# The main loop of a byte-level language tower in a new order: experts in quads, a separate step for the gating

## The chip, the cores and the metric

One NeuronCore of a Trainium2 chip runs the whole program in one launch. The time is device microseconds of that core. Engines: PE (TensorE) multiplies matrices, DVE (VectorE) and ACT (ScalarE) read its results from PSUM and work on them, POOL (GpSimd) sees SBUF only, SP (SyncE) issues most DMAs. They run side by side and wait for each other by semaphores. Each executes its own instructions in program order, so an instruction that waits holds back all behind it on its engine.

## The reference

The input is 64 sequences of 128 byte values. A tower of three layers, model width 64:

- token layer: Fourier features, a linear layer to 128, layer norm, GELU, a linear layer back to 64;
- mixer (a state-space block) on the layer norm of h: projections to z (256), x (256), B and C (64 each) and dt (4 heads); a causal convolution of width 4 and SiLU on x, B, C; then per head `y = (C B^T * decay) (x dt) + x D`, gating `y * silu(z)`, RMS norm over 256, a projection to 64, added to h. The decay is the exponential of differences of running sums of `A dt`; it is done here on whole sequences of 128 instead of chunks of 64;
- experts on the layer norm of h: eight experts, hidden width 256, ReLU; the two with the highest gate scores are weighted by a softmax of their scores:

```
gate_scores = x Wg^T + bg;  top 2, softmax -> combine (one weight per expert, mostly 0)
out = sum_e combine[e] * (relu(x W1[e]^T + b1[e]) W2[e]^T + b2[e]);  h = h + out
```

All eight experts are computed for all tokens.

## The kernel before

The work is cut into 16 groups (NG) of 4 sequences (512 token positions). After a stage of setup and tokens (22 steps, until about 115 us of the span) comes the main loop, which is a software pipeline. The program of each engine has a function `lstep(k, slot)` that holds its share of step k; `stretch` writes out the first and the last steps and puts the ones between into a hardware loop. Nothing plans the order: it is written out by hand in `lstep`, and every hand-over is an explicit `wait_ge`. Inside one step, group m = k is in the mixer's first half, o = k-1 in its second half (squares, output projection, addition to h), f = k-2 in the experts, and r = k-3 is summed and stored. There are 19 steps: f runs from step 2 to step 17.

Mixer, group m: `project_x(i)`, `project_z(i)`, `project_bc` (L1158 to L1191) write PSUM banks, ACT takes SiLU of them; DVE forms the exponents (L936), ACT the exponentials (L664), PE the products C B (L1269), DVE multiplies the two (`mix`, L947), POOL adds D on the diagonal (`skip`, L538), PE applies the result to x (L1323), DVE gates it (L958). Group o: ACT squares (L675), POOL adds halves (L562), PE sums over channels (L1280), DVE scales (L1027), POOL raises to -1/2 (L565), PE projects (L1290), DVE multiplies by the norm and adds to h (L1037, L1041), POOL squares h (L571), DVE reduces (L1048, L1050), POOL raises to -1/2 (L576), DVE writes u2, twice side by side (L1057).

Experts, group f: PE transposes u2 (L1222), DVE writes it as float16: the rounded value in rows 0 to 63 and what is left of it in rows 64 to 127 of one tile u2T (L965, L967). PE forms the gate scores (L1235); DVE picks the top two, exchanges an exponential with POOL (L557) and builds the weights (L973 to L1011); PE transposes them (L1257), ACT copies them (L690), SP writes them to DRAM and reads them back spread over 64 partitions each (L454, L459). Meanwhile the hidden layer goes in 16 chunks q of 128 hidden units (NQ): `up(q)` is two matmuls over all 128 rows, with the high and the low half of the weights, into bank 4 or 5; a ReLU by ACT or, for q in DVE_TURNS (1, 3, 5, 7, 9), by DVE moves it to one of four buffers; `down(q)` (float32) adds it to rows 0 to 63 or 64 to 127 of bank 6 or 7. After 4 chunks `weigh` (L922) multiplies by the weights. POOL adds the four products (L546, L554), PE adds the two halves (L1307), DVE adds h (L1064), SP stores. The order on PE is up, up, down, down, up, up, ..., with the mixer's matmuls between.

## Time and profile before

| | us |
|---|---|
| median of 3 runs (lowest, highest) | 630.64 (629.23, 632.5) |
| the profiled execution's own time | 632.82 |
| its span in the trace | 630.9 |
| busy: PE, DVE, ACT, POOL | 542.0, 513.3, 319.5, 299.7 |

The profile's page names for the costliest groups a line of the kernel, an engine, the operation, what it writes and reads, how often, and the mean time of one. The busy share per slice of the span shows PE and DVE at 8 or 9 tenths from about 155 us to 600 us. PE's instructions overlap in the pipeline, so a matmul's own duration says less than the distance between the starts of two that follow each other. The granted clock of PE is given as a share of 2.4 GHz; it is 1.00 or 0.50.

### The profile page before, as it was taken

What the parts mean: (1) busy time and instruction counts of PE and PEld (TensorE: products, weight loads), DVE (VectorE), ACT (ScalarE), POOL (GpSimd) and SP (SyncE); (2) the same over time, 40 slices, a digit from 0 to 9 for tenths busy, and PEclk for the clock granted to TensorE, in tenths of its full rate; (3) what the DMA queues carried; (4) which work ended last, traced back from release to release, by engine and by line L of the source; (5) the groups of instructions that cost most, each with busy time, mean ns of one, the idle gap of its engine ahead of it and who ended that gap; (6) DMA issues with size and microseconds to landing.
All of it is one profiled execution on the core that took longest, in us unless ns stands there. A gap on an engine that the chain in (4) does not pass through costs nothing.

```text
span 630.9 us, 12287 instructions
## 1 busy us (share of the span) xinstructions
PE 542.0 (86%) x3426; PEld 298.0 (47%) x3426; DVE 513.3 (81%) x1409; ACT 319.5 (51%) x574; POOL 299.7 (47%) x273
## 2 busy tenths in 40 slices
PE   0387774667999999999999999999999999998987
PEld 0155553446554545454545455464545454543424
DVE  1689998677798889898988888898989898988452
ACT  0345584452746465555455556556464656552322
POOL 3968886035263535363535445362636353635220
PEclk9999997666999999999999999999999999998998
DMA  5501111301224140404040404042332314030221
GB/s 115 116 9 27 33 27 34 117 38 59 61 79 98 47 118 26 132 13 134 8 134 8 134 9 133 25 119 47 101 64 78 99 44 134 8 68 9 69 50 43
DMA packets 37264, 42.11 MB, mean 67 GB/s; under 512 B 25395, under 2 KB 26358, under 8 KB 35062
## 3 DMA queue, kind: packets, MB, share of 16 engines
q1 hardware_dynamic: 30550, 39.96, 23.7%
q10 hardware_dynamic: 6688, 1.83, 1.8%
q8 instruction: 13, 0.21, 0.1%
q14 instruction: 13, 0.11, 0.1%
HBM read 37.20 MB, written 2.49 MB: 63 GB/s over the span
## 4 chain that ended last, share of the span: by engine, by line
PE 51%; DVE 21%; issue 12%; POOL 6%; DMA 4%; ACT 3%; DVEq 1%; SPq 1%; POOLq 0%; ACTq 0%
PE bank L1214 16%; PE bank L1200 12%; PE bank L1323 4%; PE bank L1290 4%; PE bank L1307 3%; DMA share<-share_dram 3%; PE bank L1269 2%; PE bank L1280 2%; DVE dec L936 2%; POOL inv L484 2%; DVE prod L922 2%; PE bank L1170 2%; DVE u2T L965 2%; DVE hid L912 2%; PE bank L1257 2%
## 5 line engine op out<-in xcount | busy, mean ns | idle before, releaser
L643 ACT ACTIVATE hid<-bank,eb 128x512 f32<-128x512 f32 x176 | 115.1, 682 | 97.5 <-PE bank L1200 97.1
L1214 PE MATMUL bank<-hid,ew 128*64 128x512 f32 x512 | 137.4, 619 | 2.0 <-DVE prod L922 1.4
L1200 PE MATMUL bank<-u2T,ew_hi 128*128 128x512 f16 x256 | 98.6, 385 | 6.3 <-DVE hid L912 4.8
L538 POOL TENSOR_TENSOR dec<-dec,dskip_eye 128x512 f32<-128x512 f32 x64 | 80.4, 1269 | 45.9 <-DVE dec L947 45.8
L1200 PE MATMUL bank<-u2T,ew_lo 128*128 128x512 f16 x256 | 97.9, 382 | 0.0
L912 DVE TENSOR_SCALAR hid<-bank,eb 128x512 f32<-128x512 f32 x80 | 59.8, 747 | 35.3 <-PE bank L1200 35.3
L936 DVE SCALAR_TENSOR_TENSOR dec<-csb,cs,mask 128x128 f32<-128x128 f32 x256 | 82.1, 389 | 5.1 <-DVE score L973 4.2
L565 POOL TENSOR_TENSOR yrstd<-yvar,mhalf 128x4 f32<-128x4 f32 x16 | 16.3, 1017 | 130.4 <-DVE yvar L1027 130.4
L947 DVE SCALAR_TENSOR_TENSOR dec<-dec,dt,bank 128x128 f32<-128x128 f32 x256 | 69.8, 340 | 4.9 <-ACT dec L664 3.3
L1200 PEld LDWEIGHTS bank<-u2T,ew_hi 128*128 128x128 f16 x256 | 25.8, 101 | 68.3 <-ACT hid L643 36.9
L1214 PEld LDWEIGHTS bank<-hid,ew 128*64 128x64 f32 x512 | 28.9, 135 | 59.5 <-issue 46.4
L922 DVE SCALAR_TENSOR_TENSOR prod<-bank,eb,share 128x512 f32<-128x512 f32 x64 | 47.5, 744 | 9.7 <-DMA share<-share_dram 7.0
L651 ACT ACTIVATE xs<-bank 128x512 f32<-128x512 f32 x32 | 19.1, 598 | 66.4 <-PE bank L1170 66.4
L1323 PE MATMUL bank<-dec,xs 128*64 128x128 f32 x512 | 36.8, 289 | 9.2 <-POOL dec L538 9.2
L1170 PE MATMUL bank<-wc_hi,ut_parts 128*128 128x256 f16 x256 | 42.6, 290 | 1.8 <-DMA ut_pair<-ut_parts 1.8
L546 POOL TENSOR_TENSOR prod<-prod 128x512 f32<-128x512 f32 x30 | 42.8, 1428 | 1.4
L1323 PEld LDWEIGHTS bank<-dec,xs 128*64 128x64 f32 x512 | 34.3, 145 | 16.1 <-issue 9.0
L554 POOL TENSOR_TENSOR acc<-prod 128x512 f32<-128x512 f32 x15 | 19.0, 1265 | 43.2 <-DVE prod L922 43.2
L664 ACT ACTIVATE dec<-dec 128x512 f32<-128x512 f32 x64 | 35.0, 617 | 0.2
L1290 PE MATMUL bank<-wo,yg 128*128 128x128 f32 x256 | 34.1, 289 | 0.0
L1089 PE MATMUL bank<-wsc,shift_sb 97*128 97x512 f32 x32 | 21.7, 767 | 13.4 <-POOL wsc L497 13.3
L1057 DVE TENSOR_TENSOR u<-h,rstd 128x512 f32<-128x512 f32 x16 | 25.5, 1591 | 9.2 <-POOL rstd L576 9.2
(175 smaller groups left out, 1029.7 us busy)
## 6 DMA issues: line engine op xcount, KB each, us to landing
csb<-cs_dram SPq DMA_DIRECT2D x16, 1024.0 KB, 5.7
share<-share_dram SPq DMA_DIRECT2D x32, 512.0 KB, 5.9
ut_pair<-ut_parts SPq DMA_DIRECT2D x32, 64.0 KB, 2.5
out_tower<-res SPq DMA_DIRECT2D x16, 128.0 KB, 2.0
dec<-in_ew1T ACTq DMA_DIRECT2D x2, 512.0 KB, 9.1
prod<-in_convT SPq DMA_DIRECT2D x1, 768.0 KB, 12.6
ew<-in_ew2T ACTq DMA_DIRECT2D x1, 512.0 KB, 15.1
csb<-in_winT SPq DMA_DIRECT2D x2, 161.0 KB, 7.0
```

The lines of the kernel that those rows point to most:

```text
L538: pool.tensor_tensor(dec[:, b], dec[:, b], dskip_eye[:, :, :], ALU.add).then_inc(skip_ready, 1)
L546: pool.tensor_tensor(prod[:, 0, :], prod[:, 0, :], prod[:, p, :], ALU.add) \
L643: act.activation(hid[:, q % 4, :], bank[4 + q % 2][:, :], ACT.Relu, bias=eb1[:, half(q):half(q) + 1]) \
L912: dve.tensor_scalar(hid[:, q % 4, :], bank[4 + q % 2][:, :], eb1[:, half(q):half(q) + 1], 0.0, ALU.add, ALU.max).then_inc(hid_dve, 1)
L922: dve.scalar_tensor_tensor(prod[:, p, :], down_bank(f + 2, p)[:, :], eb2[:, p:p + 1], share[:, p, :], ALU.add, ALU.mult).then_inc(prod_rea ...
L936: ins = dve.scalar_tensor_tensor(dec[:, b, i, :], csb[:, col, :], cs[:, bass.ds(m * (GB * NH) + col, 1)], mask[:, :], ALU.subtract, ALU.min)
L947: ins = dve.scalar_tensor_tensor(dec[:, b, i, :], dec[:, b, i, :], dt[:, bass.ds(m * (GB * NH) + (b * NH + i), 1)], bank[1][:, b * T:(b + ...
L1170: ins = pe.matmul(bank[2 * i][:, j * DI:(j + 1) * DI], u[:, seq, c0:c0 + T], w_[:, 0:DI], start=(n == 0), stop=(n == len(conv_parts) - 1))
L1200: ins = pe.matmul(bank[4 + q % 2][:, :], w_[:, half(q) * 128:(half(q) + 1) * 128], u2T[:, :], start=(n == 0), stop=(n == 1))
L1214: pe.matmul(down_bank(k, p)[e * D:(e + 1) * D, :], ew2[:, half(q), :], hid[:, q % 4, :], start=(j == 0), stop=(j == 1)).then_inc(down_done, 1)
L1290: ins = pe.matmul(bank[0][:, j * 2 * D:(j + 1) * 2 * D], yg[:, i, j * T:(j + 1) * T], wo[:, i].rearrange("p i d -> p (i d)"), start=(i == ...
L1323: ins = pe.matmul(bank[2 + i][hh * HD:(hh + 1) * HD, j * T:(j + 1) * T], xs[:, slot, j, 2 * i + hh, :], dec[:, j, 2 * i + hh, :], start=Tr ...
```

## The change

- One more pipeline step: gating gets group g = k-2, the experts f = k-3, the result r = k-4. There are 20 steps; experts run from step 3 to step 18. u2 as float16 is kept twice (`slot`), in two tiles u2hi and u2lo, each with both copies in its two row halves.
- `up` works in row halves: of a pair of chunks one uses rows 0 to 63 and the other rows 64 to 127 of weights and data. Three matmuls a chunk (high high, high low, low high) in place of two, four banks (4 to 7).
- Order on PE: four chunks up, other work, four chunks down (one bank, 3).
- x, z, squares, output projection and the second half of L1323 take turns in bank 0; B and C, u2, scores, result, weights and the first half of L1323 take turns in bank 2; the C B products have bank 1.
- DVE takes 4 ReLUs (3, 7, 11, 15), ACT 12. u2 is written by ACT (four activations of 128x128). Norm and addition to h are one instruction per sequence instead of two for all.
- SP asks for the running sums of the next group as soon as the exponents of this one are formed. DVE's loop body holds two steps.

```diff
-        L_LEAD, L_STEPS = 4, NG + 3
+        L_LEAD, L_END, L_STEPS = 6, NG, NG + 4
...
+                if live(m) and not at(k, NG - 1):
+                    sp_.wait_ge(exponent_ready, (m + 1) * GB)
+                    load_sums(m + 1)
...
+                if live(g):
+                    sp_.wait_ge(combT_ready, g + 1)
+                    if after(g, 1):
...
+                    if after(g, 1):
+                        sp_.wait_ge(prod_ready, NP * g)
+                    sp_.wait_ge(share_saved, 16 * g + 16)
...
+                if live(g):
+                    pool.wait_ge(var3_ready, g + 1)
+                    pool.tensor_tensor(rstd3[:, :], var3[:, :], mhalf[:, :], ALU.pow).then_inc(rstd3_ready, 1)
+                skip(0)
+                skip(1)
+                add_pair(1)
+                if live(g):
+                    pool.wait_ge(gap_ready, g + 1)
                     pool.tensor_tensor(egap[:, :], euler[:, :], gap[:, :], ALU.pow).then_inc(egap_ready, 1)
                 if live(o):
...
+                skip(2)
+                add_pair(2)
+                skip(3)
                 if live(o):
                     pool.wait_ge(yvar_ready, o + 1)
                     pool.tensor_tensor(yrstd[:, :], yvar[:, :], mhalf[:, :], ALU.pow).then_inc(yrstd_ready, 1)
...
+                if live(f) and not at(k, NG + 2):
+                    pool.wait_ge(prod_ready, NP * f + NP)
+                    pool.wait_ge(acc_sum, (NP - 1) * f + (NP - 2))
+                    if after(f, 1):
+                        pool.wait_ge(out_ps, f)
+                    pool.tensor_tensor(acc[:, :], prod[:, 0, :], prod[:, NP - 1, :], ALU.add).then_inc(acc_sum, 1)
...
+                        act.activation(hid[:, q % 4, :], bank[4 + q % 4][:, :], ACT.Relu,
...
+                relu(0)
+                relu(1)
+                relu(2)
+                if after(m, 2) and live(m):
+                    act.wait_ge(y_ps, 2 * m - 2)
+                silu_x(0)
+                if live(g):
+                    act.wait_ge(rstd3_ready, g + 1)
+                    if after(g, 1):
+                        act.wait_ge(u2T_ps, g)
+                    for b in range(GB):
+                        ins = act.activation(u2[:, b], h[:, g, b, 1, None, :].to_broadcast([128, 2, D]), ACT.Copy,
+                                             scale=rstd3[:, b:b + 1])
+                    ins.then_inc(u2_ready, 1)
                 if live(m):
...
+                    act.wait_ge(bc_ps, m + 1)
+                    if after(m, 1):
+                        act.wait_ge(g_ps, m)
+                    act.activation(bT[:, :], bank[2][0:NS, :], ACT.Silu,
+                                   scale=1.0 / WSCALE).then_inc(bc_ready, 1)
...
+                decay(0)
+                relu(4)
+                relu(5)
+                relu(6)
+                for b in range(1, GB):
+                    decay(b)
...
+                silu_x(1)
+                relu(8)
+                relu(9)
+                relu(10)
+                if live(m) and after(m, 1):
+                    act.wait_ge(yg_ready, 2 * m)
+                silu_z(0)
                 if live(o):
...
                     act.activation(ysq[:, :, :], yg[:, :, :], ACT.Square).then_inc(ysq_ready, 1)
...
                 relu(12)
                 relu(13)
+                silu_z(1)
                 relu(14)
-                relu(15)
-            stretch(act, lstep, L_LEAD, 2, NG, L_STEPS)
+                if live(g):
+                    act.wait_ge(combT_ps, g + 1)
+                    if after(g, 1):
+                        act.wait_ge(share_saved, 16 * g)
+                    act.activation(combT[:, :], bank[2][0:E, :], ACT.Copy).then_inc(combT_ready, 1)
...
+                        dve.scalar_tensor_tensor(prod[:, p, :], bank[3][:, :], eb2[:, p:p + 1],
                                                  share[:, p, :], ALU.add, ALU.mult).then_inc(prod_ready, 1)
...
+                if live(g):
+                    dve.wait_ge(hsq2_ready, g + 1)
+                    dve.tensor_reduce(ssq3[:, :], hsq2[:, :, :], AX.X, ALU.add).then_inc(ssq3_ready, 1)
+                    dve.wait_ge(ssq3_ready, g + 1)
+                    dve.tensor_scalar(var3[:, :], ssq3[:, :], 1.0 / D, LN_EPS, ALU.mult, ALU.add) \
+                       .then_inc(var3_ready, 1)
+                relu(3)
+                for b in range(GB):
+                    exponents(b)
...
+                weigh(0)
+                relu(7)
+                mix(0)
+                if at(k, 2):
...
+                if live(g):
...
+                    dve.tensor_copy(u2hi[:, slot, :], bank[2][:, :]).then_inc(u2hi_ready, 1)
+                    dve.wait_ge(u2hi_ready, g + 1)
+                    dve.tensor_tensor(u2lo[:, slot, :], bank[2][:, :], u2hi[:, slot, :], ALU.subtract) \
...
+                mix(1)
+                weigh(1)
+                if live(g):
+                    dve.wait_ge(s_ps, g + 1)
+                    dve.scalar_tensor_tensor(score[:, :, :], bank[2][:, 0:GB * E].rearrange("p (b e) -> p b e", b=GB),
...
+                relu(11)
+                if live(g):
                     for b in range(GB):
...
                     dve.tensor_tensor(gap[:, :], top[:, :, 1], top[:, :, 0], ALU.subtract).then_inc(gap_ready, 1)
                     for b in range(GB):
                         ins = dve.max_index(topi[:, b, :], top[:, b, :], score[:, b, :])
...
+                if live(r):
+                    dve.wait_ge(out_ps, r + 1)
...
+                    dve.tensor_tensor(res[:, :, :], bank[2][:, 0:GB * D].rearrange("p (b d) -> p b d", b=GB),
+                                      h[:, r, :, 0, :], ALU.add).then_inc(res_ready, 1)
+                mix(2)
+                weigh(2)
+                if live(g):
+                    dve.wait_ge(gate, 7 * g + 3)
                     dve.tensor_copy(topf[:, :, :], topi[:, :, 0:2]).then_inc(gate, 1)
...
                     dve.tensor_tensor(comb[:, :, :], pick[:, 0], pick[:, 1], ALU.add).then_inc(gate, 1)
...
+                relu(15)
+                mix(3)
...
                 if live(o):
...
+                    dve.tensor_scalar(yvar[:, :], bank[0][:, 0:GB], 1.0 / DI, LN_EPS, ALU.mult, ALU.add) \
                        .then_inc(yvar_ready, 1)
...
+                weigh(3)
                 if live(o):
                     dve.wait_ge(o_ps, o + 1)
                     dve.wait_ge(yrstd_ready, o + 1)
...
+                    for b in range(GB):
+                        hb = h[:, o, b].rearrange("p i d -> p (i d)")
+                        ins = dve.scalar_tensor_tensor(hb, bank[0][:, b * 2 * D:(b + 1) * 2 * D], yrstd[:, b:b + 1],
+                                                       hb, ALU.mult, ALU.add)
+                    ins.then_inc(h2_ready, 1)
                 gate_y(0)
                 gate_y(1)
-            stretch(dve, lstep, L_LEAD, 1, NG, L_STEPS)
+            stretch(dve, lstep, L_LEAD, 2, L_END, L_STEPS)
...
+                    if i == 0 and live(o):
+                        pe.wait_ge(yg_ready, 2 * o + 2)
+                    if i == 1:
+                        pe.wait_ge(xs_ready, 2 * m + 1)
...
+                    if i == 0:
+                        pe.wait_ge(xs_ready, 2 * m + 2)
                     if i == 1:
-                        pe.wait_ge(xs_ready, 2 * m + 2)
+                        pe.wait_ge(zs_ready, 2 * m + 1)
...
+                def products():
+                    pe.wait_ge(bc_ready, 2 * m + 2)
...
+                def turn_u2():
+                    pe.wait_ge(u2_ready, g + 1)
+                    if live(m):
+                        pe.wait_ge(bc_ready, 2 * m + 2)
...
+                def gate_scores():
+                    pe.wait_ge(u2lo_ready, g + 1)
...
+                def turn_shares():
+                    pe.wait_ge(gate, 7 * g + 7)
+                    if live(r):
+                        pe.wait_ge(res_ready, r + 1)
...
+                    for n, (w_, u_) in enumerate(((ew1_hi, u2hi), (ew1_hi, u2lo), (ew1_lo, u2hi))):
+                        for e in range(2):
+                            q, rows = q0 + e, slice(e * D, (e + 1) * D)
+                            if n == 0 and q >= 4:
+                                pe.wait_ge(*hid_done(q - 4, f))
+                            elif n == 0 and after(f, 1):
+                                pe.wait_ge(*hid_done(NQ + q - 4, f - 1))
+                            ins = pe.matmul(bank[4 + q % 4][:, :], w_[rows, half(q) * 128:(half(q) + 1) * 128],
+                                            u_[rows, 1 - slot, :], start=(n == 0), stop=(n == 2))
+                            if n == 2:
+                                ins.then_inc(hid_ps, 1)
...
+                def down(p):
+                    if live(f):
+                        for q in range(4 * p, 4 * p + 4):
+                            e, j = q % 2, (q % 4) // 2
+                            pe.wait_ge(*hid_done(q, f))
+                            if q % 4 == 0 and (p or after(f, 1)):
+                                pe.wait_ge(prod_ready, NP * f + p)
+                            pe.matmul(bank[3][e * D:(e + 1) * D, :], ew2[:, half(q), :], hid[:, q % 4, :],
+                                      start=(j == 0), stop=(j == 1)).then_inc(down_done, 1)
...
+                def mixed(i):
+                    if i == 0 and live(g):
+                        pe.wait_ge(combT_ready, g + 1)
+                    if i == 1 and live(o):
+                        pe.wait_ge(h2_ready, o + 1)
+                    elif i == 1:
+                        pe.wait_ge(zs_ready, 2 * m + 2)
...
+                            ins = pe.matmul(bank[2 - 2 * i][hh * HD:(hh + 1) * HD, j * T:(j + 1) * T],
+                                            xs[:, slot, j, 2 * i + hh, :], dec[:, j, 2 * i + hh, :],
+                                            start=True, stop=True)
+                    ins.then_inc(y_ps, 1)
+                up(0)
                 if live(m):
                     project_x(0)
...
+                    project_bc()
+                down(0)
+                up(1)
                 if live(m):
                     project_x(1)
+                    products()
+                if live(g):
+                    turn_u2()
+                down(1)
+                up(2)
+                if live(g):
+                    gate_scores()
                 if live(m):
+                    project_z(0)
+                if live(r):
+                    result()
+                down(2)
+                up(3)
+                if live(m):
+                    project_z(1)
+                if live(g):
+                    turn_shares()
+                if live(o):
+                    squares()
+                down(3)
+                if live(o):
+                    out_proj()
+                if live(m):
+                    mixed(0)
+                    mixed(1)
+            stretch(pe, lstep, L_LEAD, 2, L_END, L_STEPS)
```

## Rows read from the trace of the kernel before

**Rows 1.** busy time by stretches, each a loop step, last the tail.
```profile
115.93:135.14 19.21, 12.80 (x74) 8.06 (x74) 12.24 (x43) 10.12 (x15) 4.93 (x4) 0.68 0.27 103
135.14:155.16 20.02, 15.38 (x100) 11.59 (x98) 16.99 (x48) 7.76 (x12) 8.90 (x8) 0.76 0.13 53
363.50:393.30 29.80, 28.70 (x188) 15.11 (x186) 26.30 (x75) 16.64 (x26) 14.06 (x13) 1.00 0.28 75
574.09:601.04 26.95, 23.89 (x114) 9.28 (x113) 16.47 (x42) 8.87 (x13) 9.18 (x9) 0.87 0.20 47
601.04:622.10 21.06, 18.04 (x89) 6.07 (x88) 11.06 (x34) 7.70 (x12) 2.28 (x2) 1.00 0.26 58
622.10:630.90 8.80, 5.10 (x34) 4.62 (x32) 1.18 (x2) 0.00 (x0) 0.00 (x0) 0.71 0.10 24
```

**Rows 2.** timeline of PE (start us, us, line): up L1200, down L1214.
```profile
386.67 1.08 PE L1214 MATMUL bank<-hid,ew 128*64 128x512 f32 x4
387.68 0.39 PE L1200 MATMUL bank<-u2T,ew_hi 128*128 128x512 f16 x1
...
388.65 1.08 PE L1214 MATMUL bank<-hid,ew 128*64 128x512 f32 x4
...
391.56 2.07 PE L1214 MATMUL bank<-hid,ew 128*64 128x512 f32 x8
393.32 1.94 PE L1323 MATMUL bank<-dec,xs 128*64 128x128 f32 x31
```

**Rows 3.** timeline of PE: projections, products, squares, output projection.
```profile
365.99 0.60 PE L1170 MATMUL bank<-wc_hi,ut_parts 128*128 128x256 f16 x4
...
367.30 0.38 PE L1180 MATMUL bank<-ut_parts,wz_hi 128*128 x1
...
379.87 1.16 PE L1269 MATMUL bank<-cT,bT 64*128 64x128 f32 x8
380.95 1.05 PE L1280 MATMUL bank<-ones_col,ysum 128*128 128x1 f32 x8
381.87 2.03 PE L1290 MATMUL bank<-wo,yg 128*128 128x128 f32 x16
383.73 0.38 PE L1200 MATMUL bank<-u2T,ew_hi 128*128 128x512 f16 x1
```

**Rows 4.** timeline of DVE, steady step.
```profile
366.30 0.69 DVE L965 CAST u2T<-bank 128x512 f16<-128x512 f32 x1
...
370.87 0.36 DVE L980 MAX8 top<-score 128x8 f32<-128x8 f32 x4
...
371.90 0.73 DVE L912 TENSOR_SCALAR hid<-bank,eb 128x512 f32<-128x512 f32 x1
...
385.46 0.74 DVE L922 SCALAR_TENSOR_TENSOR prod<-bank,eb,share 128x512 f32<-128x512 f32 x1
386.13 1.11 DVE L947 SCALAR_TENSOR_TENSOR dec<-dec,dt,bank 128x128 f32<-128x128 f32 x4
387.16 0.68 DVE L1037 TENSOR_TENSOR hadd<-bank,yrstd 128x512 f32<-128x512 f32 x1
```

**Rows 5.** timeline of DVE: the cast of the chosen numbers.
```profile
372.55 1.25 DVE L992 CAST topf<-topi 128x8 f32<-128x8 uint32 x1
```

**Rows 6.** timeline of POOL at that moment.
```profile
372.49 1.28 POOL L562 TENSOR_TENSOR ysum<-ysq 128x512 f32<-128x512 f32 x1
```

**Rows 7.** timeline of DVE, step 17: that cast, what follows the gating.
```profile
606.42 0.15 DVE L992 CAST topf<-topi 128x8 f32<-128x8 uint32 x1
...
607.66 0.74 DVE L912 TENSOR_SCALAR hid<-bank,eb 128x512 f32<-128x512 f32 x1
```

**Rows 8.** timeline of ACT, first loop step: the softplus logarithm.
```profile
131.66 0.31 ACT L630 ACTIVATE share<-share 128x128 f32<-128x128 f32 x1 [2.08 <-DVE share L863]
```

**Rows 9.** timeline of PE, token stage: an idle stretch.
```profile
96.39 1.82 PE L1098 MATMUL bank<-w2x,gel 128*128 128x128 f32 x8 [2.29 <-ACT gel L610]
```

**Rows 10.** busy time by stretches, after that idle stretch.
```profile
97.00:100.00 3.00, 3.00 (x18) 2.64 (x17) 2.90 (x6) 0.59 (x1) 1.67 (x5) 0.50 0.00 0
```

More of the change, by code:

```diff
@@ L182, in build @@
         u2 = sb("u2", [128, GB, 2, D])
-        u2T = sb("u2T", [128, GT], F16)
+        u2hi = sb("u2hi", [128, 2, GT], F16)
+        u2lo = sb("u2lo", [128, 2, GT], F16)
         score = sb("score", [128, GB, E])
@@ L1223, in lstep @@
                                            ident[:, :])
                     ins.then_inc(u2T_ps, 1)
+                def gate_scores():
+                    pe.wait_ge(u2lo_ready, g + 1)
+                    if at(k, 2):
+                        pe.wait_ge(expert_weights, 2)
+                    for j in range(GB):
+                        for n, u_ in enumerate((u2hi, u2lo)):
+                            ins = pe.matmul(bank[2][:, j * E:(j + 1) * E], u_[:, slot, j * T:(j + 1) * T],
+                                            wg_parts[:, :], start=(n == 0), stop=(n == 1))
+                    ins.then_inc(s_ps, 1)
@@ new lines, in result @@
+                def result():
+                    if at(k, L_STEPS - 1):
+                        parts = [prod[:, p, :] for p in range(NP)]
+                        pe.wait_ge(prod_ready, NP * NG)
+                    else:
+                        parts = [acc[:, :]]
+                        pe.wait_ge(acc_sum, (NP - 1) * (r + 1))
+                    if live(g):
+                        pe.wait_ge(gate, 7 * g + 1)
+                    else:
+                        pe.wait_ge(combT_ready, NG)
+                        pe.wait_ge(res_ready, r)
+                    for j in range(GB):
+                        for n_, part in enumerate(parts):
+                            ins = pe.matmul(bank[2][:, j * D:(j + 1) * D], part[:, j * T:(j + 1) * T],
+                                            pairs[:, :], start=(n_ == 0), stop=(n_ == len(parts) - 1))
+                    ins.then_inc(out_ps, 1)
@@ new lines, in squares, with out_proj @@
+                def squares():
+                    pe.wait_ge(ysum_ready, o + 1)
+                    if live(m):
+                        pe.wait_ge(zs_ready, 2 * m + 2)
+                    for j in range(GB):
+                        ins = pe.matmul(bank[0][:, j:j + 1], ysum[:, j * T:(j + 1) * T], ones[:, :],
+                                        start=True, stop=True)
+                    ins.then_inc(yssq_ps, 1)
+                def out_proj():
+                    pe.wait_ge(yvar_ready, o + 1)
+                    for j in range(GB):
+                        for i in range(2):
+                            ins = pe.matmul(bank[0][:, j * 2 * D:(j + 1) * 2 * D], yg[:, i, j * T:(j + 1) * T],
+                                            wo[:, i].rearrange("p i d -> p (i d)"), start=(i == 0), stop=(i == 1))
+                    ins.then_inc(o_ps, 1)
```

408 lines of the change are left out of this document (101 added, 307 removed).

## The prediction

> **What bounds the kernel now.** I read the busy time by stretches first, then the timelines of one steady step, engine by engine, then the first and last steps. In the steady step, PE is busy 28.70 of 29.80 us at full clock, DVE 26.30, ACT 16.64, POOL 14.06 [rows 1]. Twelve steps repeat that period, so PE bounds the main loop before. The first two steps have no experts (19.21 and 20.02 us, clock 0.68 and 0.76), the next fourteen have everything, then two have no new mixer (26.95 and 21.06 us), then 8.80 us of last sums and store [rows 1]. So what counts is the new period times 13 full steps, plus what the extra step costs at both ends.
>
> **What it saves on PE.** Before, a pair of ups and the change to down takes 0.97 us (387.68 to 388.65), a pair of downs and the change back 1.01 (386.67 to 387.68) [rows 2]. One 512-column pass is thus about 0.22 us; an up pair has four. Two downs run side by side in the two column halves: four of them, followed by another column-half operation, take 1.76 (391.56 to 393.32) [rows 2]. The new up has three passes a chunk. No row shows two row halves side by side. Bounds: fully side by side, 12 matmuls in 6 slots, 1.3 us per quad; one after the other, 2.6. The nearest row is the down in column halves, which do overlap, so I take 1.3. A quad of downs I take at 2.0: 1.76, plus 0.1 and 0.15 for the changes on either side, which are what the pairs show over 0.87 and 0.86. A step then holds 4 x 3.3 = 13.2 us of expert work where it held 7 x 1.98 + 0.97 + 1.76 = 16.6 (one x, C B or output block between them adds nothing). PE work falls from about 28.5 to 25.2 us.
> The Trainium skill ("TensorE: Matmul & The Clock Gate", Part 3) says matmuls in distinct row groups run concurrently, measured 3.07x for four; that would make 1.3 right, and serial 2.6 wrong. No run here shows it yet.
>
> **What now stands in line.** I walk the new step from the start of up(0), t = 0. A hand-over costs about 0.1 to 0.2 us.
> - PE: up(0) 1.3; x(0) 1.31 (365.99 to 367.30, [rows 3]); B and C six passes, 1.3; down(0) 2.0; up(1) 1.3; x(1) 1.31; products 1.08 (379.87 to 380.95, [rows 3]). Products end at 9.6. Their waits are met: the ReLUs of ACT at 0.65 each, SiLU of x and of B, C fit in between.
> - DVE can't do mix(0) before the products: 9.8. By then it has done the exponents and is idle. From there it has one unbroken queue: mix 1.03 (386.13 to 387.16), u2hi and u2lo 0.7 each, mix(1), weigh 0.67 (385.46 to 386.13), score 0.2, ReLU 0.65 (371.90 to 372.55, [rows 4, 5]), top, gap, index 1.03 (370.87 to 371.90), result 0.35, mix(2), weigh(2): 8.1 us, so 17.9. Then topf to comb, 1.24 undisturbed (606.42 to 607.66, [rows 4, 7]): 19.1.
> - But the cast topf takes 1.25 us in the steady step and 0.15 in a late one [rows 5, 7]. It ends at 373.80, when POOL's sum, begun 0.06 us earlier, ends at 373.77 [rows 6]. It is 1.25 in most steps: DVE's SBUF-to-SBUF instruction waits for POOL's whole instruction. Before, the rest of the gating ran after it with POOL idle. Now POOL has skip(2) and add_pair(2), 1.28 each [the size of rows 6], released by mix(2) and weigh(2), the two instructions just before topf. And add_pair(1) stands on POOL when gap comes: gap +0.7. With that mix(2) ends at 18.0, ysum holds POOL until 18.3, the two sums end at 20.8. Either topf or what follows waits for the last, then about 1.1 is left: comb at 21.9. Without any such wait comb would stand at 19.1 and the period at 26.8.
> - Off that chain, PE has finished z(1) at 18.8 (9.6 + transposes 0.5 + down 2.0 + up 1.3 + scores and z 0.7 + result 1.0 + down 2.0 + up 1.3 + z 0.45). It stands about 3 us until comb. The saving of up(2), up(3), down(1), down(2) dies there.
> - PE after comb: transposes 0.45, squares 0.92 (380.95 to 381.87), down(3) 2.0, output projection 1.86 (381.87 to 383.73, [rows 3]): 27.2. DVE's four updates of h, of the size of a mix, with hand-over: 1.2. The second half of L1323 waits for them: half of 1.94, 1.0 [rows 2]. Period 29.4 to 29.7; I take 29.6.
> The Trainium skill ("SBUF — State Buffer", Who interferes with whom) limits this to DVE instructions in a two-port mode or with two SBUF inputs against a POOL instruction that reads SBUF. By that rule mix, weigh, score and ReLU with PSUM operands are free and the gating's small two-input instructions are not; the row of the cast agrees with it, 1.25 us against 0.15.
>
> ACT has one ReLU and four small writes of u2 more (20 of 29 us busy): hidden, its nearest margin is the ReLU of chunk 10 before down(2), 0.3 us; if it is gone, that wait adds to the period one to one. DVE loses a ReLU, u2 and one pass over h, about 3 us, but before mix(0) and around down(3), where it waits for PE. SP: the weights' read-back still waits for weigh(3), then some 7 us; it lands at 4 to 5 in the next step, needed at 7. The running sums start after the exponents, a whole step early. The queues behind these waits hold nothing else urgent.
>
> **The ends.** In the new step 0, ACT's logarithm stands ahead of the second SiLU of x. Before, it waited 2.08 us for DVE, until 131.66 [rows 8], after both SiLUs. Now from about 130: table 1.3, SiLU 0.6, z and SiLU twice in one bank 3.0 at low clock, then both halves of L1323 3.8 and gating 0.7: the next x starts at 139 instead of 135.1. Steps 1 and 2 run the same single-bank chain, at the low clock of such steps [rows 1]: x 2.5, B C 2.3, SiLUs 1.2, table 1.3, exponentials 2.2, table 1.3, SiLU 0.6, z 0.9, SiLU and square 1.9, three POOL sums 3.8 and squares 0.9 in part beside each other (+3), output projection 3.5, h 1.3, L1323 1.9, gating 0.7: 24.6, and 26 with the gating. Experts begin at 139 + 24.6 + 26 = 190, not 155.2. The end: three expert steps without a mixer, each four quads at 3.9 (up 1.3, the first ReLU 0.8, down 1.8) plus the rest, 20, and the last two with 3 us for weights that land late: 20 + 18 + 20 = 58, then 8.8.
>
> **Sum.** 190 + 13 x 29.6 + 58 + 8.8 = 642 of span, against 630.9. The profiled execution's own time was 1.9 above its span: 644. It was 2.2 above the median, so 642 as a median. PE's 3 us of idleness may drop its clock: after 2.29 us idle in the token stage [rows 9] it was 0.50 for some 3 us [rows 10]. Each such drop costs about 1.7 us. I count two: 645. The break-even period is (630.9 - 190 - 58 - 8.8) / 13 = 28.8.
>
> **Rivals.**
> - A, chance 0.2: faster. DVE's gating is not held up, or only by one POOL sum, because POOL falls behind or ahead of it. For it: DVE is free in a late step [rows 7]. Against: mix(2) and weigh(2) release POOL right before it in every step. Period 26.8 to 28.3: 606 to 625. Decides from 28.8 downward.
> - B, 0.2: the clock of PE drops in most steps after the idle stretch. For: rows 9 and 10. Against: full clock in the steady step before [rows 1], though without such idleness. Period 31.2: 663.
> - C, 0.06: row halves don't run side by side. up(0) and up(1) on the chain add 2.6, the last three steps some 15: 13 x 32.2 and 73 at the end, 690.
> - D, 0.1: all is as forecast, but the first steps keep the full clock and the chain is 0.6 shorter: no change, 628 to 634.
> My forecast (635 to 655) has 0.44.
>
> Range 618 to 668; it leaves out the fast half of A, all of C and the slow end of B. About 0.5%, 3 us, is what a measurement can tell from no change. Faster 0.2, same 0.1, slower 0.7.
>
> **What would show it.** Right: starts of up matmuls about 0.11 us apart in the mean (two per slot); a wait of PE for comb at L1257's successor of 2 to 3.5 us in each step; topf or a two-input gating instruction of about 1 us with a POOL sum beside it; steady period 29 to 30; first ReLU of the experts near 190. Wrong: a period below 28.8, PE waiting instead for h, down(2) or z, or experts starting before 180.

## The result and the profile after

The changed kernel takes 675.97 us (median of 4 runs, 674.74 to 683.15), the kernel before 630.43 in the same comparison: a ratio of 1.0742 of the means, 95% interval 1.0661 to 1.0823. All ratios below are of means, all differences of medians. The forecast was 645, range 618 to 668. It is slower, as said, but by 45 us and not by 14.

The profile's page of the changed kernel first: span, busy time, the slices of DVE and of the granted clock, and one queue.

```profile
span 673.2 us, 12493 instructions
...
PE 544.9 (81%) x3682; PEld 303.5 (45%) x3682; DVE 463.1 (69%) x1409; ACT 344.6 (51%) x655; POOL 293.6 (44%) x273
...
DVE  2688987575686868676757867676667667855532
...
PEclk9978986788598989999899979798979899979999
...
q14 instruction: 36, 0.29, 0.2%
```

PE's clock is below 1.0 in many slices of the main loop, where the step before held 1.00 [rows 1]. q14 is a queue that loads instructions: 36 packets, and 13 before.

Busy time by stretches, each one loop step from the first up to the next; the last is the tail. Columns as in [rows 1]: start and end, length, then the busy time of PE, PE's weight loads, DVE, ACT and POOL (with the number of instructions), PE's granted clock, the busy share of the DMA engines, GB/s.

```profile
184.70:215.35 30.65, 27.38 (x197) 13.74 (x196) 22.96 (x73) 18.09 (x30) 13.62 (x12) 0.94 0.18 55
...
276.87:307.94 31.07, 28.33 (x204) 14.86 (x202) 23.14 (x74) 18.09 (x30) 13.62 (x12) 0.95 0.27 74
307.94:340.61 32.67, 29.93 (x204) 16.08 (x203) 23.16 (x74) 18.10 (x30) 13.61 (x12) 0.90 0.27 76
340.61:372.62 32.01, 28.37 (x206) 14.89 (x204) 23.17 (x74) 18.10 (x30) 13.66 (x12) 1.00 0.23 65
372.62:405.30 32.68, 29.94 (x206) 16.08 (x204) 23.16 (x74) 18.09 (x30) 13.62 (x12) 0.90 0.27 77
405.30:440.30 35.00, 31.51 (x205) 16.38 (x204) 23.25 (x74) 18.10 (x30) 13.66 (x12) 0.90 0.22 61
...
471.44:507.74 36.30, 31.59 (x204) 16.65 (x202) 23.25 (x74) 18.10 (x30) 13.66 (x12) 0.91 0.27 71
...
603.60:673.20 69.60, 56.77 (x354) 25.01 (x352) 30.91 (x86) 26.65 (x47) 14.52 (x13) 0.96 0.19 45
```

The 13 full steps take 418.9 us (603.60 - 184.70), 32.2 each, where 29.6 was forecast. Eleven have a clock of 0.90 to 0.95. In each of them the clock is at 1.2 GHz (0.50) without a break once, for at least 3.3 us in the six steps at 0.94 or 0.95 and at least 6.7 us in the five at 0.90 or 0.91. One of each:

```profile
463.60:466.90 3.30, 3.30 (x8) 0.61 (x7) 0.31 (x2) 0.00 (x0) 2.24 (x2) 0.50 0.03 5
395.40:402.10 6.70, 6.70 (x24) 3.84 (x24) 1.68 (x5) 0.36 (x1) 3.42 (x3) 0.50 0.01 2
```

The first experts begin at 184.7, and the end takes 69.6.

PE in the step that begins at 372.62: start, us, line (up L1237, down L1254). These answer to [rows 2, 3].

```profile
388.15 1.94 PE L1254 MATMUL bank<-hid,ew 128*64 128x512 f32 x8
390.02 0.39 PE L1237 MATMUL bank<-u2hi,ew_hi 64*128 64x512 f16 x2
390.25 0.38 PE L1237 MATMUL bank<-u2lo,ew_hi 64*128 64x512 f16 x2
390.46 0.38 PE L1237 MATMUL bank<-u2hi,ew_lo 64*128 64x512 f16 x2
...
391.65 0.38 PE L1177 MATMUL bank<-ut_parts,wz_lo 128*128 x1
394.46 0.60 PE L1222 MATMUL bank<-ident,comb 128*8 128x128 f32 x4 [2.42 <-DVE comb L1049]
394.89 1.37 PE L1280 MATMUL bank<-ones_col,ysum 128*128 128x1 f32 x8
396.19 3.68 PE L1254 MATMUL bank<-hid,ew 128*64 128x512 f32 x8
399.80 3.12 PE L1288 MATMUL bank<-wo,yg 128*128 128x128 f32 x16
```

Two row halves share a slot of 0.22 us, so a quad of ups is 1.3 as forecast; a quad of downs is 1.87 (388.15 to 390.02), 2.0 forecast. After z, PE stands 2.42 us for comb (the tile with one weight per expert, the end of the gating on DVE), and right behind that the same downs take 3.6 us: PE is at 1.2 GHz.

DVE and POOL at that moment, two timelines. They answer to [rows 5, 6].

```profile
388.32 0.59 DVE L1016 TENSOR_TENSOR gap<-top 128x4 f32<-128x4 f32 x1
...
391.40 1.10 DVE L1030 CAST topf<-topi 128x8 f32<-128x8 uint32 x1
...
392.61 0.18 DVE L1034 RECIPROCAL prob<-gsum 128x4 f32<-128x4 f32 x1
392.82 0.90 DVE L1036 TENSOR_TENSOR prob<-egap,prob 128x4 f32<-128x4 f32 x1
...
405.41 0.69 DVE L969 TENSOR_TENSOR yg<-bank,zs 128x512 f32<-128x512 f32 x1 [0.56 <-PE bank L1303]
410.39 0.42 DVE L974 TENSOR_REDUCE ssq<-hsq 128x4 f32<-128x256 f32 x1 [4.29 <-issue]
```
```profile
387.61 1.28 POOL L545 TENSOR_TENSOR prod<-prod 128x512 f32<-128x512 f32 x1
...
391.20 1.27 POOL L537 TENSOR_TENSOR dec<-dec,dskip_eye 128x512 f32<-128x512 f32 x1
392.42 1.27 POOL L545 TENSOR_TENSOR prod<-prod 128x512 f32<-128x512 f32 x1
```

gap, topf and the product for the second share each end with a POOL instruction. The reciprocal between them runs beside POOL's sum in 0.18. The last row of DVE is new: after the end of a step it does nothing for 4.29 us, on "issue", which means that it waited for nothing that the profile shows. The waits of the two engines, in total:

```profile
PE bank L1222 <- DVE comb L1049: 37.6, 16, 3.4
```
```profile
DVE ssq L974 <- issue: 18.8, 4, 5.5
```

The four stops lie in steps 8, 10, 12 and 14: where DVE's two-step loop body jumps back. The kernel before has no such row. The steps 8 and 14 are the two of the thirteen that have a clock of 1.00, although PE waits 2.25 us for comb in them too; they take 32.0 and 32.1.

### The profile page after: what moved, and what is told of

The parts are those of the page before. It is cut to its first block, busy times and chain, and to the rows that moved or that the text cites. A ratio compares the mean times of both kernels' runs of the same rounds, so it can differ in the third digit from the quotient of the medians.

```text
span 673.2 us, 12493 instructions
## 1 busy us (share of the span) xinstructions
PE 544.9 (81%) x3682; PEld 303.5 (45%) x3682; DVE 463.1 (69%) x1409; ACT 344.6 (51%) x655; POOL 293.6 (44%) x273
## 3 DMA queue, kind: packets, MB, share of 16 engines
q1 hardware_dynamic: 30550, 39.96, 21.9%
## 4 chain that ended last, share of the span: by engine, by line
PE 36%; DVE 24%; issue 17%; ACT 11%; POOL 6%; DMA 3%; DVEq 1%; SPq 1%; ACTq 1%; POOLq 0%
PE bank L1254 11%; PE bank L1288 6%; DVE dec L957 5%; PE bank L1237 4%; PE bank L1167 3%; PE bank L1280 3%; PE bank L1303 2%; DVE prod L932 2%; ACT L661 2%; ACT dec L661 2%; DMA share<-share_dram 2%; DVE h L1064 2%; POOL inv L483 2%; DVE topf L1030 2%; ACT hid L642 2%
## 5 line engine op out<-in xcount | busy, mean ns | idle before, releaser
L1254 PE MATMUL bank<-hid,ew 128*64 128x512 f32 x512 | 151.8, 684 | 8.9 <-DVE prod L932 4.8
L1254 PEld LDWEIGHTS bank<-hid,ew 128*64 128x64 f32 x512 | 37.5, 149 | 70.8 <-issue 47.6
L946 DVE SCALAR_TENSOR_TENSOR dec<-csb,cs,mask 128x128 f32<-128x128 f32 x256 | 68.5, 346 | 0.3 <-DMA csb<-cs_dram 0.3
L921 DVE TENSOR_SCALAR hid<-bank,eb 128x512 f32<-128x512 f32 x64 | 48.0, 750 | 11.1 <-PE bank L1237 8.9
L1237 PE MATMUL bank<-u2hi,ew_hi 64*128 64x512 f16 x256 | 49.6, 384 | 0.0
L1237 PE MATMUL bank<-u2lo,ew_hi 64*128 64x512 f16 x256 | 48.8, 378 | 0.0
L1237 PE MATMUL bank<-u2hi,ew_lo 64*128 64x512 f16 x256 | 48.8, 378 | 0.0
L1288 PEld LDWEIGHTS bank<-wo,yg 128*128 128x128 f32 x256 | 37.8, 234 | 20.1 <-issue 19.5
L1222 PE MATMUL bank<-ident,comb 128*8 128x128 f32 x64 | 10.4, 289 | 37.6 <-DVE comb L1049 37.6
L1064 DVE SCALAR_TENSOR_TENSOR h<-bank,yrstd,h 128x128 f32 (+1 forms) x64 | 18.0, 344 | 30.3 <-PE bank L1288 30.3
L550 POOL TENSOR_TENSOR rstd<-var,mhalf 128x4 f32<-128x4 f32 x16 | 16.3, 1019 | 46.2 <-DVE var L976 46.2
L1237 PEld LDWEIGHTS bank<-u2hi,ew_hi 64*128 64x128 f16 x256 | 12.4, 94 | 50.8 <-issue 43.2
```

Source lines behind the costliest of these rows:

```text
L921: dve.tensor_scalar(hid[:, q % 4, :], bank[4 + q % 4][:, :], eb1[:, half(q):half(q) + 1], 0.0, ALU.add, ALU.max).then_inc(hid_dve, 1)
L946: ins = dve.scalar_tensor_tensor(dec[:, b, i, :], csb[:, col, :], cs[:, bass.ds(m * (GB * NH) + col, 1)], mask[:, :], ALU.subtract, ALU.min)
L1237: ins = pe.matmul(bank[4 + q % 4][:, :], w_[rows, half(q) * 128:(half(q) + 1) * 128], u_[rows, 1 - slot, :], start=(n == 0), stop=(n == 2))
L1254: pe.matmul(bank[3][e * D:(e + 1) * D, :], ew2[:, half(q), :], hid[:, q % 4, :], start=(j == 0), stop=(j == 1)).then_inc(down_done, 1)
L1288: ins = pe.matmul(bank[0][:, j * 2 * D:(j + 1) * 2 * D], yg[:, i, j * T:(j + 1) * T], wo[:, i].rearrange("p i d -> p (i d)"), start=(i == ...
```

## Experiments

**1. POOL's sums of products behind the gating.** From the changed kernel:

```diff
                 skip(1)
-                add_pair(1)
 ...
                 skip(2)
-                add_pair(2)
                 skip(3)
 ... (power for yrstd)
+                add_pair(1)
+                add_pair(2)
```


> POOL's add_pair(1) and add_pair(2) moved behind yrstd, nothing else. Theory (POOL's sums hold up the gating on DVE, which makes PE stand before turn_shares and drops its clock): of the chain the wait of gap (0.4 us) and one of the two waits (topf, prob; 1.0 and 0.7 us) go, comb comes 1 to 1.8 us earlier, PE's wait for it falls from about 2.4 us to 0.6 to 1.4, the clock drops in fewer steps. Period from 32.2 mean to 29 or 30, total 630 to 650. Rival (the chain is set by something else, POOL's order doesn't matter): 670 to 680.

Measured 647.31 us, ratio to before 1.0265 (1.0237 to 1.0293): 28.7 less than the changed kernel. gap takes 0.17 and the product 0.16 again; topf is still held by the third skip sum (1.12). PE's waits for comb fall from 37.6 to 22.1 us. DVE is held by POOL's sums, and these two cost this much, in two parts: comb comes some 1.1 us earlier in each step (PE waits 1.30 where it waited 2.42), and the clock falls in seven of the thirteen full steps instead of eleven.

**2. PE kept at work.** Eight extra 512-column matmuls with a result nobody reads, before the wait for comb:

```diff
                 def turn_shares():
-                    pe.wait_ge(gate, 7 * g + 7)
                     if live(r):
                         pe.wait_ge(res_ready, r + 1)
+                    if live(m):
+                        pe.wait_ge(gate, 7 * g + 1)
+                        for _ in range(8):
+                            pe.matmul(bank[2][:, :], wz_hi[:, 0:128], ut_parts[:, bass.ts(m, GB), PAD:PAD + T],
+                                      start=True, stop=True)
+                    pe.wait_ge(gate, 7 * g + 7)
```


> Eight extra matmuls of 512 columns (unused result, overwritten) on PE just before it waits for comb in turn_shares, in the steps that have a mixer group. They take 1.7 us of a wait of 2.4. Theory (the low clock after the idle stretch costs about 1.8 us in a typical step, 23 us in all): granted clock 1.00 in nearly all full steps, same wait for comb, 650 to 657. Rival (the steps are long because the chain is long, the clock is a bystander): no change, 672 to 680.

Measured 652.19, ratio 1.0339 (1.03 to 1.0378): 23.8 less, with more work done. The granted clock is 1.00 in all thirteen full steps; the undisturbed step takes 29.45 with the extra matmuls in it. Every second step from step 8 on takes 32.9 to 33.1, because DVE's stops remain (21.7 us).

**3. DVE's main loop written out.**

```diff
-            stretch(dve, lstep, L_LEAD, 2, L_END, L_STEPS)
+            stretch(dve, lstep, L_END, 2, L_END, L_STEPS)
```


> DVE's program of the main loop written out in full, no hardware loop on DVE. Theory (DVE stands 4.3 to 5.5 us at the start of every second step because its two-step loop body has to be fetched again after the jump back; of each about 2.7 us reach the end): the four stalls before ssq go, 663 to 668. Rival (the stall has another cause, such as the instruction's own wait or DMA traffic): stalls stay, 672 to 680; or written-out code stalls elsewhere, as much or more.

Measured 657.83, ratio 1.0433 (1.0407 to 1.046): 18.1 less. No DVE row on issue in the loop. The first eleven full steps take 30.7 to 30.8 at a clock of 0.94; the thirteenth has the full clock, and PE waits 2.33 us for comb in it as in the others:

```profile
493.94:524.70 30.76, 28.23 (x205) 14.90 (x204) 23.22 (x74) 18.12 (x30) 13.63 (x12) 0.94 0.25 74
557.04:586.16 29.12, 26.60 (x204) 14.31 (x203) 23.12 (x74) 18.12 (x30) 13.61 (x12) 1.00 0.14 34
```

So the period without stop and drop is 29.12, and a drop costs 1.64. Writing the loop out gained 18, more than the 8 to 13 that I had expected. Not all of it is the standing itself: the second 3.4 us at the low clock is gone from all but one step too.

**4. Both chunks of a pair in the same row half**, so one after the other:

```diff
-                            q, rows = q0 + e, slice(e * D, (e + 1) * D)
+                            q, rows = q0 + e, slice(0, D)
```


> Both chunks of a pair use rows 0 to 63, so that their matmuls can't run side by side; all else the same. Theory (row halves do overlap, the pairing gives 1.3 us per quad, and half of it is on the chain): two quads before the products add 2.6 us per step, but PE no longer stands idle before comb, so the clock stays up (minus 1.8): 13 x 0.8 plus 15 at the end, 690 to 705. Rival (pairing is worth nothing, since PE waits anyway): within 1% of 676. Rival (pairing is worth its full 5.2 us per step): 740 to 760.

Measured 697.95, ratio 1.1081 (1.1045 to 1.1116), 22 more. The slots are now 0.43 us apart (384.81, 385.25, 385.68). The 5.2 us more work a step made the thirteen full steps 1.0 longer in the mean (33.2 for 32.2), for two reasons: PE waits 0.7 us for comb where it waited 2.4, and the clock is 1.00 in twelve of the thirteen steps.

**5. Row halves alone, in the kernel before.** u2hi, u2lo and wg_parts as in the change; PE's order as before:

```diff
-                        up(2 * n)
-                        up(2 * n + 1)
+                        up_pair(2 * n)
```


> The kernel before, its order of work unchanged, with one part of the change alone: two fp16 tiles of u2 with 128 rows and each pair of ups as six passes in row halves, side by side (three slots of 0.22 us for two chunks, where four stood). Theory (the parts of the change are good by themselves, the time is lost in the new order of DVE, POOL and PE around the gating): a pair of ups takes 0.65 + 0.1 instead of 0.97, eight pairs a step, so the steady period falls from 29.8 by 1.8 to 28.0 and the time by 16 x 1.8 = 28: 603, at best; with some of it lost because a chunk's ReLU (0.65 us) now has less time to hide in, 603 to 616. Rival (row halves gain nothing as long as DVE and ACT take the same chunks: DVE, 26.3 of 29.8 us busy, becomes the bound): the period stays above 29.2 and the time above 620.

Measured 633.52, ratio 1.0045 (1.0016 to 1.0075). The theory fell. The stretch of one step reads:

```profile
389.66:419.48 29.82, 28.95 (x206) 14.60 (x204) 26.24 (x75) 16.88 (x26) 13.95 (x13) 1.00 0.29 75
```

Six passes in three slots took the place of four slots in eight pairs, and neither the period (29.80 before) nor PE's busy time (28.70) fell. PE's timeline shows why less was taken away than the 1.7 us of slots. From the first matmul of a pair to what follows it, the eight pairs take 7.35 us together instead of 8.11: four take 0.75 or 0.76 where 0.96 or 0.97 stood, but the first three gain little (0.10 us together), and the seventh takes 1.15 for 0.97. And x(1), the transposes of the weights, z, the output projection and the result, each just ahead of a pair, take some 0.1 us longer until the pair starts. What is left is some 0.3 us a step.

```profile
413.63 0.79 PE L1202 MATMUL bank<-u2hi,ew_hi 64*128 64x512 f16 x2
414.04 0.60 PE L1202 MATMUL bank<-u2lo,ew_hi 64*128 64x512 f16 x2
414.26 0.59 PE L1202 MATMUL bank<-u2hi,ew_lo 64*128 64x512 f16 x2
414.78 1.08 PE L1217 MATMUL bank<-hid,ew 128*64 128x512 f32 x4
```

In this seventh pair the rows of the matmuls have 0.59 to 0.79 us, where those of an undisturbed pair have 0.38 or 0.39, the starts are up to 0.52 apart, and no wait is listed: a matmul that stands can count as busy. So this run does not decide whether PE's work set the step before. The rival named DVE; its busy time is the same 26.24 and its longest waits are for ups of PE (0.91 and 0.54 us), while PE waits for DVE (0.53 for comb, 0.32 for a ReLU). Which hand-over closes the circle I didn't settle.

**6. Experiments 1 and 3 together.** 

> The changed kernel with the two sums of products moved behind the gating on POOL and DVE's main loop written out without a jump back. Theory (the excess over the forecast is clock drops after PE's wait for comb plus the stops of DVE at the jump back; each mends on its own, and they add): moving the sums gave -28.7, writing out gave -18.1; together the steady period is 28.3 where the clock holds, 29.9 where it falls once a step. 184.7 + 13 x 28.3..29.9 + 68 = 621 to 641; I take 630, so about as fast as the kernel before. Rival (the two hide each other: the stops of DVE are what PE waits for in comb as well): no better than the sums moved alone, 645 to 648.

Measured 627.11, ratio 0.9929 (0.9899 to 0.996). The two add up: 28.7 + 18.1 = 46.8 expected from the parts, 48.9 measured. This run shows the price of the clock by itself once more, since its steps are alike in nearly all else:

```profile
301.44:329.34 27.90, 26.60 (x204) 14.31 (x203) 22.00 (x74) 18.09 (x30) 13.31 (x13) 1.00 0.29 81
329.34:358.89 29.55, 28.24 (x205) 14.84 (x204) 21.90 (x74) 18.10 (x30) 14.98 (x14) 0.94 0.29 80
358.89:386.79 27.90, 26.60 (x205) 14.30 (x204) 21.90 (x74) 18.09 (x30) 12.65 (x11) 1.00 0.28 79
```

One drop costs 1.65 us. PE's waits for comb are 1.1 here, and the clock fell in one step of three (four of thirteen).

**7. The kernel before with a two-step body on DVE.**

```diff
-            stretch(dve, lstep, L_LEAD, 1, NG, L_STEPS)
+            stretch(dve, lstep, L_LEAD, 2, NG, L_STEPS)
```


> The kernel before with nothing changed but DVE's main loop body: two steps long instead of one, as in the changed kernel. Theory (a long body makes DVE stop for 4 to 5.5 us at each jump back): six jumps with such a stop; DVE has 3.5 us of slack in a step of 29.8, and what it does at the step's start (the two tiles of u2, then gating) is needed soon by PE's first up, so 2 to 4.5 us of each are seen: 643 to 658. Rival 1 (the stop belongs to the new order of waits, not to the length of the body): no stop, 631. Rival 2 (the stop comes but the slack hides it): under 634, with a row of DVE idle on issue for 4 us or more.

Measured 630.69, ratio 0.9997 (0.9973 to 1.0022), no DVE row on issue in the loop with its five jumps back, 14 packets of q14. "A long body stops DVE" fell: this one has 305 instructions in the compiled program, the changed kernel's 291. What differs is where it begins, 544 instead of 690.

**8. The gating in front.** As experiment 6, and on DVE:

```diff
-                mix(2)
-                weigh(2)
                 if live(g):
                     dve.wait_ge(gate, 7 * g + 3)
 ... (topf to comb)
+                weigh(2)
+                mix(2)
                 relu(15)
```


> As the kernel with POOL's sums moved and DVE's loop written out, and on DVE the cast of the expert numbers up to the shares moved in front of the third block of mixing and the third weighing, so that neither POOL's third skip sum nor these two (1.7 us) stand before the shares. Theory (the chain DVE gating, with POOL's lock, then PE, sets the period): the shares come at 17.4 to 18 in the step, before PE has finished z at 18.8, PE's wait for them is under 0.5 us, the clock holds, and the period falls to 26.3 to 27: 184.7 + 13 x 26.6 + 68 = 598, range 592 to 612, faster than both kernels. Rival (something behind the shares is as late: the updates of h, POOL's skip sums before the mixed product, or the running sums from DRAM): the wait for the shares goes and another of the same length comes; the period stays above 28 and the time above 620.

Measured 609.42, ratio to before 0.9648 (0.9612 to 0.9684): faster than both kernels. PE doesn't wait for comb any more from the second full step on. (weigh(2) and mix(2) also changed places with each other; what that is worth by itself wasn't tried.) A step, and PE's timeline in it:

```profile
376.20:403.41 27.21, 26.67 (x204) 14.38 (x204) 21.70 (x74) 17.98 (x30) 13.81 (x13) 1.00 0.32 85
```
```profile
395.13 0.38 PE L1178 MATMUL bank<-ut_parts,wz_lo 128*128 x1
395.35 0.60 PE L1223 MATMUL bank<-ident,comb 128*8 128x128 f32 x4
```

**9 and 10. Where DVE's loop body lies.** 84 cheap writes as DVE's first instructions in the changed kernel, and 146 in the kernel of experiment 7 (both while DVE waits for the ids):

```diff
         def _(dve):
+            for c in range(84):
+                dve.memset(filler[:, c:c + 1], 0.0)
```


> The changed kernel with 84 writes of one column of an unused tile as the first instructions of DVE, which waits there for the ids anyway; nothing else differs, but DVE's main loop of 291 instructions (18.6 KB) starts 84 instructions later in its program: at instruction 774 instead of 690. Theory (where the body lies decides whether a jump back finds its code: from 690 the body reaches from 2.70 to 3.83 blocks of 16 KB, and the fetching ahead has left the first block behind when the jump comes; from 774 it lies between 3.02 and 4.16, ends early in its second block, and the code is still there): the four stops of DVE before the first sum of squares (4.5, 4.3, 4.4 and 5.5 us, 18.8 together) are gone, as with the loop written out, and the time falls by 11 to 18 us: 658 to 665. The Trainium skill (Runtime Inference & Cold Start, Instruction fetch mechanics) speaks of blocks of 16 KB and a window of two. Rival (the stop belongs to the jump itself, or to the length of the body): the four stops stay, 676 within 3.

> The kernel before with the two-step body on DVE (305 instructions, no stop seen when it began at instruction 544, 2.12 to 3.31 blocks of 16 KB) and 146 such writes in front, so that the body begins at instruction 690 as in the changed kernel (2.70 to 3.88 blocks). Theory (the place decides): DVE now stops for 4 to 5.5 us at some or all of its five jumps back, with a row of idle on issue ahead of the cast of u2; with 3.5 us of slack in DVE's step, 1 to 4 of each are seen: 636 to 651. Rival 1 (the stop is made by something else in the changed kernel): no such row, 630.7 within 2. Rival 2: the stop comes and the slack hides it, a row of 4 us or more but under 634.

Measured 665.19, ratio 1.0536 (1.0493 to 1.0579), so 10.8 less, although the first x of step 1 starts 2.6 us later than in the changed kernel (139.97, 137.32): no stop in the loop, 17 packets of q14. And 645.24, ratio 1.0208 (1.0163 to 1.0252), against 630.69 without the shift: 40 packets, every second step 32.4 to 32.7 instead of 29.8, and five stops, in total and one of them:

```profile
DVE u2T L968 <- issue: 12.9, 5, 2.7
```
```profile
405.31 0.69 DVE L968 CAST u2T<-bank 128x512 f16<-128x512 f32 x1 [2.50 <-issue]
```

The same body stops or doesn't stop by its place. The Trainium skill speaks of this ("Runtime: NRT & Kernel Launch", Instruction fetch mechanics; the expectation gives it another title): instructions come in blocks of 16 KB ahead of time, two are kept, and a branch to one that isn't there waits for its load. The four kernels fit that, but do not prove it. Counted in such blocks, the bodies reach from 2.12 to 3.31 (no stop), 3.02 to 4.16 (none), 2.70 to 3.83 and 2.70 to 3.88 (stops at each jump back). All four lie in two neighbouring blocks, so two kept blocks alone would let none of them stop; those that stop reach far into their second block, as if the first had by then given way to a third. That last step isn't shown, and how far into its second block a body may reach wasn't tried, nor the place of its start apart from that of its end.

**11. The gating in front, alone**, on the changed kernel. 

> The changed kernel with one edit alone: on DVE the gating from the cast of the expert numbers to the shares stands in front of the third mixing and the third weighing. POOL's sums stay where they are, DVE's loop too. Theory (what holds the shares back is that mix(2) and weigh(2) stand before them and release POOL's two instructions right there; order alone mends it): PE's wait for the shares falls from 2.4 us to under 1, the clock holds in most steps, the period is 27.2 to 28 but for the stops of DVE at the jump back, some 3 us each: 184.7 + 13 x 27.5 + 4 x 3 + 68 = 622, range 612 to 636. Rival (POOL's first sum of products, before the power for the gap, holds the gating as well): the wait stays above 1.5 us and the time above 640.

Measured 634.41, ratio 1.0056 (1.0039 to 1.0074), 41.6 less than the changed kernel by the place of two lines. The granted clock from 242.32 to 564.47 us is 1.00. A step takes 28.3 to 28.7, and 30.3 to 30.5 every second one from step 8 on: DVE's stops are still there, 17.2 us in four, but each lengthens its step by only 1.6 to 1.8 us (3.5 to 3.6 in experiment 2).

**12. Experiment 8 with the row halves one after the other** (edit of experiment 4). 

> The kernel with the gating in front, POOL's sums moved and DVE's loop written out (609.4 us), but both chunks of a pair of ups in the same row half, so one after the other: 2.6 us a quad instead of 1.3. Theory (row halves gain nothing in the kernel before and little in the changed one only because PE waits for others there; where PE is the bound they count in full): 4 x 1.3 = 5.2 a step, period 27.2 + 5.2 = 32.4, 13 x 5.2 + 3 x 5.2 at the end = 83: 692, range 680 to 697. Rival (as in the changed kernel, where the same edit cost 22 us, or the kernel before, where row halves changed nothing): 609 to 635.

Measured 686.42, ratio 1.0885 (1.0829 to 1.094): 77 more. Each step takes 32.37, with DVE busy 41.84 of 60 us:

```profile
380.00:440.00 60.00, 59.12 (x371) 30.56 (x369) 41.84 (x144) 34.80 (x57) 24.36 (x21) 1.00 0.20 60
```

The same edit costs 22 us where PE waits for the gating (experiment 4) and 77 where PE is the bound.

## Why the prediction was right in sign and wrong in size

- **What bounds the kernel before: open.** I read 28.70 of 29.80 as "PE bounds". Experiment 5 took 1.7 us of slots from it, of which only some 0.3 were left in the step, and gained nothing. It neither confirms nor refutes the reading; it shows that a busy share doesn't prove it.
- **The saving on PE: right.** Row halves do run side by side, 1.3 a quad; rival C is dead (experiment 4 shows what it would have been). The downs are 1.87, 0.13 below my term.
- **The chain DVE, POOL, comb: right.** gap, topf and the product are held as the prediction walked it, PE stands 2.42 us where I had about 3, and the period without clock drops and stops is 29.12 (experiment 3), 29.6 forecast. comb stands at 21.8 in the step, 21.9 forecast. Rival A is dead as well; experiments 8 and 11 show that it needed the gating in front.
- **The ends: right within errors that partly cancel, which is luck.** 184.7 for 190, and 69.6 for 58 + 8.8.
- **"I count two" drops: this step failed.** I priced a drop at 1.7 (1.65 in experiment 6) and had rival B for the case that it comes in most steps, at 0.2; for "two" I gave no reason. It came in eleven of thirteen, and lasted twice as long in five: the missing clock of these steps (one minus the clock, times the step) sums to 26.8 us, some of it where PE would have waited in any case. "Full clock in the steady step before" was a poor reason against it: that step's PE has no wait above 0.8 us.
- **A term that was missing: DVE's loop body became two steps long and moved.** This step failed too: the sum has nothing for the written-out lead and the unroll factor of the diff, and gives no reason. Without the four stops the time is 18.1 less in experiment 3 and 10.8 less in experiment 9, where the code in front is longer.

The steps took 418.9 - 384.8 = 34.1 us more than forecast without drops. By experiment 3, the period was forecast 0.48 too long (13 x 0.48 = 6.2 less), and one drop in each step adds 13 x 1.64 = 21.3. Its thirteen steps take 399.7, those of the changed kernel 19.2 more: the stops, and the longer low clock, which isn't theirs alone (experiment 9 has no stop and still two such steps). -6.2 + 21.3 + 19.2 is 34.3. With the ends (-5.3, +2.8) the 34.1 make 642 + 31.6 = 673.6, and the span is 673.2. The 3.4 for two drops are the part of it that I had. Why the clock held in steps 8 and 14, and why the low stretch was the longer one in five steps, is open.

So the matmul time was saved, and PE then stood for comb; the standing cost PE its clock; and a second loss came from DVE's code. With the gating first, POOL's two sums behind it and DVE's loop written out, the same matmuls give 609, with the gating first alone 634.

The right sign owes much to luck. With 29.12 a step, the changed kernel would have a span of 184.7 + 13 x 29.12 + 69.6 = 632.9 (an estimate from experiment 3 and the measured ends), 2.0 above the kernel before. The 642 that the walk gave without drops was too high by 9, and nearly all that makes the kernel slower are the drops and the stops, the two terms that failed.

## What to carry to other kernels

Work taken from the busiest engine is worth what the chain through the others leaves of it: put the small instructions that this engine will wait for in front of the bulk work of their engine, and not right behind what releases an SBUF instruction on POOL. Where a forecast has PE standing 2 us in each period, price the clock drop in each period, not in a few. When the body of a loop grows or moves, look at its jumps back: a row "on issue" at each and more instruction packets showed the stops here, and 84 idle instructions in front or a written-out loop mended them. The same instructions in front can also bring the stops (experiment 10), so look at the trace again after any change of the code ahead of the loop.

## What the hardware showed that I had not expected

- A jump back can cost DVE 4.2 to 5.6 us of standing in the changed kernel and its variants (2.5 to 2.7 in experiment 10), by the position of the body: 13 to 17 packets of instructions without in the kernels with a loop, 36 and 40 with.
- In the changed kernel PE waits 2.2 to 3.1 us for comb in each of the thirteen full steps; the clock fell in eleven and held in two. In experiment 6, with waits of 1.1 us, it fell in one step of three (27.9 or 29.55 us). In experiment 11 PE waits up to 1.3 us for h in most steps and the clock holds. The longer stops of DVE came with steps at 1.00 as well as at 0.90.
- Two matmuls in the two row halves take the 0.22 us of one, but five of the operations ahead of such a pair took some 0.1 us longer until the pair started (experiment 5: 1.97 for 1.86 us at the output projection); the downs didn't (1.01).
- PE's busy time in the profile is no measure of its work: 28.70 and 28.95 of 29.8 us, though the second kernel's pairs have three slots of 0.22 us in place of four.
